# One-pass attention on a graph: the links of a group's join one step further apart, eleven pairs between product and weighing, a ring of 15 one-hots

## The chip, the cores and the metric

One core of a Trainium2 chip runs the whole program as one launch. The metric is the device time in microseconds (us), the median of three runs. Below, one profiled execution is read; its times are microseconds from the start of its span, unless they are marked ns.

## What is computed

Four graph layers, each followed by a residual sum and a layer norm, over 3125 nodes with 256 features and 53125 edges. The edges are sorted by destination. The change touches the second layer alone, attention with 8 heads of 32:

```python
q = (nfeat @ Wq.T).reshape(n, HEADS, HEAD_DIM) / SCALING
k = (nfeat @ Wk.T).reshape(n, HEADS, HEAD_DIM)
v = (nfeat @ Wv.T).reshape(n, HEADS, HEAD_DIM)
attn = jnp.einsum('ehd,ehd->eh', k[src], q[dst]) + attn_bias
m = jax.ops.segment_max(attn, dst, num_segments=n)
a = jnp.exp(attn - m[dst])
a = a / jax.ops.segment_sum(a, dst, num_segments=n)[dst]
out = jax.ops.segment_sum(v[src] * a[:, :, None], dst, num_segments=n)
return out.reshape(n, FEAT) @ Wo.T
```

## The kernel before

Edges lie in 464 tiles of up to 128, each belonging to one block of 128 destination nodes. Attention goes over them once. Two tiles are a pair (232 pairs, `NP`), eight pairs a group (29, `GROUPS`; `GP` = 8, `GRP` = 16 tiles). Each engine runs a written-out list of steps s, one pair advancing per step, and works through its list strictly in order. Semaphores alone tie the lists together.

What happens to a pair u:

- GpSimd gathers the key and value rows of its edges' sources (L512, two gathers a pair) into a ring of 14 pairs, `kvr`. A slot is free when the pair 14 earlier has been weighed (`a_weigh`).
- ScalarE makes its one-hots of destinations (`pair_onehots`, L730 and L733) in a ring of `OHR` = 14 in `S`, three steps ahead; the ring's slot is free when the pair 14 earlier has been summed (`a_sum`).
- TensorE turns the one-hots (`pair_turn`, L1059 and L1060), ScalarE copies them (`pair_turned`, L740), TensorE picks the queries of the destinations with them (`pair_pick`, L1068 and L1069, one step ahead).
- VectorE multiplies keys and queries (`pair_product`, L1549) and sums by head (`pair_score`, L1559).
- `LAG` = 10 steps later VectorE weighs the values with the shares (`pair_weigh`, L1651), ScalarE puts the types beside them (`pair_tail`, L749), TensorE sums both tiles over the destinations (`pair_sum`, L1078 and L1079; it waits for weighing and tail), and one step later VectorE adds the sum to the block's accumulator (`pair_add`, L1671).

Between product and weighing of a group lies its join: maxima over the edges of a node, also where a node's edges run over tiles and groups, and the exponentials. Its links, in order, with r the step after the group's last product (`r = s % 8`, group `g = s // 8 - 1`):

1. VectorE adds the bias (`group_scores`, L1567), TensorE turns the scores (`turn_scores`, L1091), VectorE runs two scans (`tile_maxima`, L1594 to L1598), TensorE orders the ends by head (`ends_by_head`, L1097): r = 0.
2. VectorE carries maxima over tiles (`group_carries`, L1606 to L1622), TensorE spreads them (`carries_out`, L1102), VectorE runs two more scans and subtracts (`group_shares`, L1628 to L1640), ScalarE takes the exponentials (`exponentials`, L759), TensorE turns them (`turn_shares`, L1107), ScalarE copies them out (`shares_out`, L765): r = 1.
3. TensorE and ScalarE make the factor by which what a node has so far is rescaled (`rescale`, L1112; `rescale_out`, L771): r = 2.

The group's first weighing (at r = 2) waits for `share`, its first addition for `Fs`. In step s TensorE's list is: turn(s+2), pick(s+1), the join's links of this r, sum(s-LAG). So the links stand ahead of the sum. VectorE's list is: group_scores at r = 0, product(s), carries at r = 1, score(s), maxima at r = 0, group_shares at r = 1, weigh(s-LAG), add(s-LAG-1). ScalarE's is: turned(s+1), one-hots(s+3), tail(s-LAG), and then at r = 1 the factors, exponentials and shares_out. SyncE loads parts of X back after weighing number 224 and after the last rescaling product.

The tables in the tail of the arena (`spare`) take the room of a part of X that lies in DRAM in this stage.

Of the kernel before, what the change touches and what calls it, by code (L numbers as in the profile page):

```python
# [5 lines left out]
F32 = mybir.dt.float32  # L6
I32 = mybir.dt.int32
# [3 lines left out]
ACT = mybir.ActivationFunctionType  # L11
# [3 lines left out]
P = 128  # L15
# [8 lines left out]
AHEAD = WIN * U  # L24
GRP = 16
SLOTS_KV = 28
LAG = 10
GT = 5
GW = GT * P
GH = GW // 2  # L30
# [92 lines left out]
def gnn_kernel(nc, x, src, dst, edge_attr, edge_type, edge_weight, w0, b0, wq, wk, wv, wo, rel,  # L123
# [13 lines left out]
    N, D = x.shape  # L137
    E, H = edge_attr.shape
# [3 lines left out]
    NB = -(-N // P)  # L142
# [5 lines left out]
    NP = T // 2  # L148
    GROUPS = T // GRP
# [24 lines left out]
    with ExitStack() as ctx:  # L174
        def sb(name, shape, dt=F32):
            return ctx.enter_context(nc.sbuf_tensor(name, shape, dt))
# [12 lines left out]
        ACCW = D + H + NREL  # L189
        acc = sb("acc", [P, NB * ACCW])  # L190
        Q = sb("Q", [P, NB * D])
        S = sb("S", [P, T * H])
        rec = sb("rec", [P, T * RECW], I32)
        recf = rec[:, :].bitcast(F32)
        rec3 = rec[:, :].rearrange("p (t c) -> p t c", c=RECW)
# [44 lines left out]
        iota_f = sb("iota_f", [P, 512])  # L240
        dstl = sb("dstl", [P, T])

        rows4 = sb("rows4", [1, 4 * T], I32)
        bs_row = [rows4[:, 0:T], rows4[:, T:2 * T]]
        as_row = [rows4[:, 2 * T:3 * T], rows4[:, 3 * T:4 * T]]
        b_first = rows4[:, T:T + T2]
# [46 lines left out]
        flags = spare[:, 6 * P:6 * P + 2 * FW].rearrange("p (a n) -> p a n", a=2)  # L293
        ohn = spare[0:H, 6 * P + 2 * FW:7 * P + 2 * FW]
        dg = spare[:, 7 * P + 2 * FW:8 * P + 2 * FW]
        assert X_CUT > 0 and SLOTS_KV * KW + 8 * P + 2 * FW <= NG_ROWS + 2 * NWT * P + NB * D
        raw = A[:, :]
        ms1, ms = AT[:, 0, :], AT[:, 1, :]
        apart = posi[0:H, 0:T + 1].bitcast(F32)
# [7 lines left out]
        HMT = triP[0:H, :]  # L307
        mask16 = sb("mask16", [P, GRP])
        neg16 = sb("neg16", [P, GRP])
        Dm = sb("Dm", [P, 2, GRP])  # L310
        fe = sb("fe", [P, 2, GRP])
        far = sb("far", [P, 2])
        cr = sb("cr", [H, 2 * (GRP + 1)])
        cy = sb("cy", [H, 2, GRP])
        Ml = sb("Ml", [H, 2])
        hs = sb("hs", [H, 4])
        rF = sb("rF", [H, H])
        Fs = sb("Fs", [P, H])
        OHR = SLOTS_KV // 2
        ohr = S[:, 0:OHR * 2 * P].rearrange("p (u j n) -> p u j n", j=2, n=P)  # L320
        by_group = S[0:H, OHR * 2 * P:OHR * 2 * P + 4 * GROUPS].rearrange("p (k g) -> p k g", k=4)
        ncont, nF0, brk = by_group[:, 0, :], by_group[:, 1, :], by_group[:, 2:4, :]
        assert OHR * 2 * P + 4 * GROUPS <= T * H
        ohTr = oh[:, :, :].rearrange("p (u j) n -> p u (j n)", j=2)
        tabs_ = ohT[:, :, :].rearrange("p (u j) n -> p u j n", j=2)
        prod_row = gru[0:1, 0:T]
# [42 lines left out]
        def s_(name):  # L369
            if name not in block_sems:  # L370
                block_sems[name] = sem(name)
            return block_sems[name]
# [266 lines left out]
        def _(act):  # L639
# [84 lines left out]
                act.copy(WO[c], WT[:, c, WCOL["wo"]:WCOL["wo"] + D]).then_inc(s_("wo_kept"), 1)  # L724

            def pair_onehots(u):
                if u >= OHR:
                    act.wait_ge(s_("a_sum"), u - OHR + 1)
                for j in range(2):
                    act.activation(tabs_[:, u % 2, j], iota_f[:, 0:P], ACT.Abs, bias=dstl[:, 2 * u + j:2 * u + j + 1],  # L730
                                   scale=-1.0).then_inc(s_("a_abs"), 1)
                act.wait_ge(s_("a_abs"), 2 * u + 2)
                act.activation(ohr[:, u % OHR], tabs_[:, u % 2], ACT.Relu, bias=ones[:, 0:1], scale=-1.0  # L733
                               ).then_inc(s_("a_oh"), 1)

            def pair_turned(u):
# [14 lines left out]
            def factors(g):  # L751
                joined_to(act, "gap", g + 1)
                act.activation(hs[:, 2:3], hs[:, 1:2], ACT.Exp, scale=ncont[:, g:g + 1]).then_inc(j_sem["fac"], 1)

            def exponentials(g):
                joined_to(act, "diff", g + 1)
                if g > 0:
                    joined_to(act, "eT", g)
                act.activation(es[:, :], sT[:, :], ACT.Exp).then_inc(j_sem["e"], 1)  # L759

            def shares_out(g):
                joined_to(act, "eT", g + 1)
                if g > 1:
                    act.wait_ge(s_("a_weigh"), (g - 1) * GP)
                act.copy(shares[:, g % 2], PS[7][:, 0:P].rearrange("p (t h) -> p t h", h=H)).then_inc(j_sem["share"], 1)  # L765
# [20 lines left out]
            for s in range(-3, NP + LAG + 2):  # L786
                g, r = s // GP - 1, s % GP
                joined = 0 <= g < GROUPS
                if s + 1 >= 0 and s + 1 < NP:
                    pair_turned(s + 1)  # L790
                if s + 3 < NP:
                    pair_onehots(s + 3)
                if r == 3 and 0 <= g + 1 < GROUPS:
                    nodes_in(g + 1)
                if r == 5 and 0 <= g + 1 < GROUPS:
                    nodes_out(g + 1)
                if 0 <= s - LAG < NP:
                    pair_tail(s - LAG)
                if joined and r == 1:
                    factors(g)  # L800
                    exponentials(g)
                    shares_out(g)
                if joined and r == 2:
                    rescale_out(g)

            def n2_turned(b, r, turn):
# [89 lines left out]
        def _(pe):  # L896
# [158 lines left out]
            def pair_turn(u):  # L1055
                pe.wait_ge(s_("a_oh"), u + 1)
                if u > 1:
                    pe.wait_ge(s_("a_ohT"), u - 1)
                pe.transpose(PS[u % 2][:, 0:P], ohr[:, u % OHR, 0], ident[:, :])  # L1059
                pe.transpose(PS[u % 2][:, P:2 * P], ohr[:, u % OHR, 1], ident[:, :]).then_inc(s_("a_turn"), 1)  # L1060

            def pair_pick(u):
                tile = tiles.at(2 * u, 2 * u % U)
# [8 lines left out]
            def pair_sum(v):  # L1072
                pe.wait_ge(s_("a_weigh"), v + 1)
                pe.wait_ge(s_("a_tail"), v + 1)
                if v > 1:
                    pe.wait_ge(s_("a_add"), v - 1)
                ps = PS[4 + v % 2][:, 0:WW]
                pe.matmul(ps, ohr[:, v % OHR, 0], sums_in[:, v % 2, 0], start=True, stop=False)  # L1078
                pe.matmul(ps, ohr[:, v % OHR, 1], sums_in[:, v % 2, 1], start=False, stop=True  # L1079
                          ).then_inc(s_("a_sum"), 1)  # L1080

            def turn_nodes(g):
# [5 lines left out]
            def turn_scores(g):  # L1088
                joined_to(pe, "sg", g + 1)
                joined_to(pe, "nodes", g + 1)  # L1090
                pe.transpose(PS[6][:, 0:P], sg[:, :], ident[:, :]).then_inc(j_sem["T"], 1)  # L1091

            def ends_by_head(g):
                joined_to(pe, "D", g + 1)
                if g > 0:
                    joined_to(pe, "Fs", g)
                pe.matmul(PS[7][0:H, 0:2 * GRP], HM[:, :], Dm[:, :, :].rearrange("p a t -> p (a t)"),  # L1097
                          start=True, stop=True).then_inc(j_sem["J"], 1)

            def carries_out(g):  # L1100
                joined_to(pe, "gap", g + 1)
                pe.matmul(PS[7][:, 0:2 * GRP], HMT[:, :], cy[:, :, :].rearrange("p a t -> p (a t)"),  # L1102
                          start=True, stop=True).then_inc(j_sem["far"], 1)

            def turn_shares(g):
                joined_to(pe, "e", g + 1)
                pe.transpose(PS[7][:, 0:P], es[:, :], ident[:, :]).then_inc(j_sem["eT"], 1)  # L1107
# [5 lines left out]

            for s in range(-2, NP + LAG):
                g, r = s // GP - 1, s % GP
                joined = 0 <= g < GROUPS
                if s + 2 < NP:
                    pair_turn(s + 2)
                if s + 1 >= 0 and s + 1 < NP:
                    pair_pick(s + 1)  # L1120
                if r == 4 and 0 <= g + 1 < GROUPS:
                    turn_nodes(g + 1)
                if joined and r == 0:
                    turn_scores(g)
                    ends_by_head(g)
                if joined and r == 1:
                    carries_out(g)
                    turn_shares(g)
                if joined and r == 2:
                    rescale(g)  # L1130
                if s - LAG >= 0:
                    pair_sum(s - LAG)

            def n2_wo(b, r, turn):
                pe.wait_ge(s_("n2_aTc"), b + 1)
# [150 lines left out]
        def _(dve):  # L1286
# [388 lines left out]
            for s in range(NP + LAG + 1):  # L1675
                g, r = s // GP - 1, s % GP
                joined = 0 <= g < GROUPS
                if r == 5 and 0 <= g + 1 < GROUPS:
                    group_types(g + 1)
                if r == 7 and 0 <= g + 1 < GROUPS:  # L1680
                    run_flags(g + 1)
                if joined and r == 0:
                    group_scores(g)
                if s < NP:
                    pair_product(s)
                if joined and r == 1:
                    group_carries(g)
                if s < NP:
                    pair_score(s)
                if joined and r == 0:  # L1690
                    tile_maxima(g)
                if joined and r == 1:
                    group_shares(g)
                if 0 <= s - LAG < NP:
                    pair_weigh(s - LAG)
                if s - LAG - 1 >= 0:
                    pair_add(s - LAG - 1)

            dve.wait_ge(s_("a_add"), NP)
            dve.wait_ge(s_("x_back"), 32)  # L1700
# [173 lines left out]
```

## Time and profile before

| | |
|---|---|
| median of 3 runs | 3347.66 us (3346.36 to 3348.42) |
| the profiled execution | 3346.67 us |
| its span | 3345.0 us |
| TensorE busy in the span | 77% |
| VectorE | 58% |
| GpSimd | 39% |
| ScalarE | 28% |
| attention in the span | about 1212 to 2032 us |

The span is the time between the first and the last instruction. Each engine's busy share is a mean over stages with different work. A row of the timeline gives start, duration, engine, line and operation, and in brackets how long the engine had stood before it and which instruction ended that. A product of float32 on TensorE is two passes, hence "x2". Durations of TensorE overlap: the next one starts before the first has ended.

### The profile page before, as it was taken

How to read it: one execution, taken by the hardware profiler on the slowest of the kernel's cores; microseconds unless marked ns; L12 is line 12 of the kernel's file. 1: busy time of each engine (PE TensorE's matmuls, PEld its weight loads, DVE VectorE, ACT ScalarE, POOL GpSimd, SP SyncE). 2: the span in 40 equal slices, each digit the busy share in tenths (PEclk: the TensorE clock that was granted, in tenths of full speed). 3: DMA queues.
4: the chain of work that ended last, by engine and by line, in shares of the span. 5: the costliest groups of instructions: out<-in, count | busy, mean ns of one | idle time of the engine just before them, and what ended most of it. 6: DMA issues, size and time to landing. Idle time of an engine off the chain costs nothing.

```text
span 3345.0 us, 48467 instructions
## 1 busy us (share of the span) xinstructions
PE 2567.2 (77%) x10109; PEld 1609.4 (48%) x10111; DVE 1950.6 (58%) x5629; ACT 944.1 (28%) x2558; POOL 1292.7 (39%) x1595
## 2 busy tenths in 40 slices
PE   1057777775997877777777776777769999989998
PEld 1034444343775655555555554323336665446654
DVE  5856666764664348888888887777760004550003
ACT  1012222221001345555555541355520003550000
POOL 0747777776552045555555540000002220003443
PEclk7568878888998989999999996677889998999998
DMA  3044432223883156666655561133324541007886
GB/s 108 0 121 108 111 106 96 101 97 114 259 258 118 49 167 158 159 158 160 158 157 158 159 146 74 56 125 124 127 91 143 148 141 55 1 1 231 264 280 221
DMA packets 311980, 443.78 MB, mean 133 GB/s; under 512 B 178514, under 2 KB 217392, under 8 KB 310998
## 3 DMA queue, kind: packets, MB, share of 16 engines
q0 software_dynamic: 100144, 332.85, 33.0%
q1 hardware_dynamic: 207640, 105.25, 11.4%
q10 hardware_dynamic: 3982, 3.24, 0.3%
q8 instruction: 84, 1.38, 0.2%
q14 instruction: 130, 1.06, 0.1%
HBM read 326.29 MB, written 121.27 MB: 134 GB/s over the span
## 4 chain that ended last, share of the span: by engine, by line
PE 46%; DVE 20%; issue 11%; DMA 10%; POOL 8%; ACT 4%; SPq 2%; DVEq 0%; POOLq 0%; ACTq 0%
PE PSA L981 16%; DMA tab_m<-arena,posi 6%; POOL tab_m L484 5%; PE PSA L1078 5%; PE PSA L1079 4%; DVE S L1760 4%; PE PSA L1068 3%; PE PSA L1069 3%; PE PSA L936 3%; PE PSA L961 3%; DMA arena<-tab_m 2%; PE PSA L1184 2%; DVE S L1761 2%; PE PSA L1186 1%; DVE work L1651 1%
## 5 line engine op out<-in xcount | busy, mean ns | idle before, releaser
L527 POOL DMA_DIRECT2D arena<-tab_A x375 | 201.4, 537 | 1085.7 <-PE PSA L981 618.6
L512 POOL DMA_INDIRECT arena<-tab_kv,srci x464 | 438.7, 945 | 368.2 <-DVE work L1651 266.5
L484 POOL DMA_INDIRECT tab_m<-arena,posi x464 | 452.5, 975 | 181.0 <-issue 94.3
L1008 PE MATMUL PSA<-arena,ohT 128*128 x928 | 361.8, 481 | 44.0 <-DVE arena L1431 25.3
L1431 DVE TENSOR_SCALAR arena<-PSA,rec 128x256 f32<-128x256 f32 x464 | 223.9, 483 | 174.1 <-DMA tab_m<-arena,posi 161.8
L673 ACT COPY ohT<-PSA 128x128 f32<-128x128 f32 x464 | 123.0, 265 | 626.5 <-PE PSA L999 619.3
L981 PE MATMUL PSA<-arena 128*128 128x384 f32 x1000 | 274.6, 438 | 6.8 <-DMA arena<-tab_A 6.8
L981 PE MATMUL PSA<-arena,Q 128*128 128x384 f32 (+1 forms) x1000 | 276.9, 436 | 2.6 <-DMA arena<-tab_A 1.3
L1184 PE MATMUL PSA<-S 128*128 128x320 bf16 x544 | 204.5, 376 | 95.8 <-DVE S L1761 58.8
L1760 DVE TENSOR_SCALAR S<-gru,cells 128x640 bf16<-128x640 f16 x544 | 209.7, 386 | 79.4 <-PE PSA L1186 76.8
L1078 PE MATMUL PSA<-work,S 128*128 128x280 f32 x464 | 182.0, 476 | 88.1 <-issue 59.8
L961 PE MATMUL PSA<-arena,oh 128*128 128x256 f32 x896 | 209.9, 387 | 50.5 <-DVE oh L1456 48.0
L730 ACT ACTIVATE ohT<-iota_f,dstl 128x128 f32<-128x128 f32 x464 | 160.9, 394 | 286.1 <-PE PSA L1079 282.4
L999 PE MATMUL PSA<-ident,oh 128*128 128x128 f32 x464 | 157.8, 340 | 100.2 <-DVE oh L1412 97.8
L981 PEld LDWEIGHTS PSA<-arena 128*128 128x128 f32 x1000 | 191.5, 192 | 89.1 <-issue 11.0
L1008 PEld LDWEIGHTS PSA<-arena,ohT 128*128 128x128 f32 x928 | 165.7, 223 | 126.3 <-issue 115.2
L981 PEld LDWEIGHTS PSA<-arena,Q 128*128 128x128 f32 (+1 forms) x1000 | 162.7, 165 | 110.7 <-issue 49.0
L961 PEld LDWEIGHTS PSA<-arena,oh 128*128 128x128 f32 x896 | 166.0, 191 | 94.4 <-issue 73.4
L1456 DVE TENSOR_SCALAR oh<-iota_f,arena,offs 128x128 f32<-128x128 f32 x448 | 146.2, 346 | 103.0 <-PE PSA L961 34.4
L1186 PE MATMUL PSA<-S 128*128 128x320 bf16 x544 | 203.9, 375 | 0.0
L1769 DVE RECIPROCAL S<-S 128x512 f32<-128x512 f32 (+1 forms) x7 | 20.2, 2960 | 298.3 <-ACT S L850 298.3
L1549 DVE TENSOR_TENSOR gru<-arena,PSA 128x512 f32<-128x512 f32 x232 | 158.6, 684 | 60.8 <-PE PSA L1069 45.8
(358 smaller groups left out, 4501.4 us busy)
## 6 DMA issues: line engine op xcount, KB each, us to landing
arena<-tab_A POOLq DMA_DIRECT2D x375, 320.0 KB
tab_A<-arena SPq DMA_DIRECT2D x125, 320.0 KB, 2.1
arena<-tab_m SPq DMA_DIRECT2D x224, 129.0 KB, 3.4
arena<-tab_m POOLq DMA_DIRECT2D x224, 129.0 KB
cells<-tab_m SPq DMA_DIRECT2D x544, 1.0 KB
rec<-tab_rec SPq DMA_DIRECT2D x464, 6.5 KB
tab_m<-arena,posi POOLq DMA_INDIRECT x464
arena<-tab_kv,srci POOLq DMA_INDIRECT x464
```

The costliest lines, as they stand in the source:

```text
L484: pool.indirect_dma_start(tab_m[0:E, :], bass.IndirectOffsetOnAxis(ap=posi[:, t:t + 1], axis=0), G[:, t % GR, :MW], None, bounds_check=E - ...
L512: pool.indirect_dma_start(arena[:, slot * KW:(slot + 1) * KW], None, tab_kv, bass.IndirectOffsetOnAxis(ap=srci[:, t:t + 1], axis=0)).then_ ...
L527: pool.dma_start(AB[:, i % NA, :], tab_A[i % NK // NB, i % NB]).then_inc(ab_in[i % NA], 16)
L730: act.activation(tabs_[:, u % 2, j], iota_f[:, 0:P], ACT.Abs, bias=dstl[:, 2 * u + j:2 * u + j + 1], scale=-1.0).then_inc(s_("a_abs"), 1)
L961: pe.matmul(PSA[:, bass.ds(slot, D)], oh[:, r, :], G[:, row, 0:D], start=False, stop=True, skip_group_check=True).then_inc(p0.used, 1)
L981: last = pe.matmul(PS[banks + 2 * c + h][0:w, 0:to - at], of(s), AB[:, i % NA, at:to], start=(s == 0), stop=(s == NB - 1))
L1008: pe.matmul(PS[4 + r % PR][:, 0:D], ohT[:, r % 4, :], X[:, ds(tile * D, D)], start=True, stop=True).then_inc(s_("send_sel"), 1)
L1078: pe.matmul(ps, ohr[:, v % OHR, 0], sums_in[:, v % 2, 0], start=True, stop=False)
L1184: pe.matmul(PSA[:, bass.ds(slot, GH)], ohs[:, t % U, :], ohd[:, t % 4, 0:GH], start=False, stop=True, skip_group_check=True)
L1186: pe.matmul(PSA[:, bass.ds(slot + 512, GH)], ohs[:, t % U, :], ohd[:, t % 4, GH:GW], start=False, stop=True, skip_group_check=True).then_i ...
L1431: dve.tensor_scalar(G[:, r, 0:D], PS[4 + r % PR][:, 0:D], column(recf, t, RECW, R_W), None, ALU.mult).then_inc(pm.added, 1)
L1760: dve.tensor_scalar(ohd[:, r % 4, :], iota_h, pair[:, 1:2], None, ALU.is_equal).then_inc(b_oh, 1)
```

## The change

In steps, a link moves as follows (r before, r after):

| link | before | after |
|---|---|---|
| tile_maxima (VectorE) | 0, ahead of weigh | 0, behind add |
| ends_by_head (TensorE) | 0 | 1 |
| group_carries (VectorE) | 1, ahead of score | 1, behind score |
| carries_out (TensorE) | 1, ahead of the sum | 1, behind the sum |
| group_shares (VectorE) | 1, ahead of weigh | 2, ahead of score |
| exponentials (ScalarE) | 1 | 2 |
| turn_shares (TensorE) | 1, ahead of the sum | 2, behind the sum |
| shares_out (ScalarE) | 1, last | 3, first |
| rescale, rescale_out | 2 | 3 |
| nodes_in, nodes_out, turn_nodes | 3, 5, 4 | 4, 6, 5 |

`LAG` becomes 11, so that a group's first weighing lies at r = 3, and the one-hots get a ring of their own length, `OHN` = 15. The ring of keys and values keeps 14. Some small tables change their place, to make room. The core of the diff:

```diff
-LAG = 10
+LAG = 11
+OHN = 15
-        S = sb("S", [P, T * H])
+        S = sb("S", [P, T * H + P])
-        rows4 = sb("rows4", [1, 4 * T], I32)
+        rows8 = sb("rows8", [H, 4 * T], I32)
+        rows4 = rows8[0:1, :]
-        Dm = sb("Dm", [P, 2, GRP])
-        fe = sb("fe", [P, 2, GRP])
+        small_at = 8 * P + 2 * FW
+        Dm = spare[:, small_at:small_at + 2 * GRP].rearrange("p (a t) -> p a t", a=2)
+        fe = spare[:, small_at + 2 * GRP:small_at + 4 * GRP].rearrange("p (a t) -> p a t", a=2)
-        ohr = S[:, 0:OHR * 2 * P].rearrange("p (u j n) -> p u j n", j=2, n=P)
+        ohr = S[:, 0:OHN * 2 * P].rearrange("p (u j n) -> p u j n", j=2, n=P)
...
-                if u >= OHR:
-                    act.wait_ge(s_("a_sum"), u - OHR + 1)
+                if u >= OHN:
+                    act.wait_ge(s_("a_sum"), u - OHN + 1)
...
+                if joined and r == 3:
+                    shares_out(g)
                 if s + 1 >= 0 and s + 1 < NP:
                     pair_turned(s + 1)
                 if s + 3 < NP:
                     pair_onehots(s + 3)
-                if r == 3 and 0 <= g + 1 < GROUPS:
+                if r == 4 and 0 <= g + 1 < GROUPS:
                     nodes_in(g + 1)
-                if r == 5 and 0 <= g + 1 < GROUPS:
+                if r == 6 and 0 <= g + 1 < GROUPS:
                     nodes_out(g + 1)
                 if 0 <= s - LAG < NP:
                     pair_tail(s - LAG)
                 if joined and r == 1:
                     factors(g)
+                if joined and r == 2:
                     exponentials(g)
-                    shares_out(g)
-                if joined and r == 2:
+                if joined and r == 3:
                     rescale_out(g)
...
-                if r == 4 and 0 <= g + 1 < GROUPS:
+                if r == 5 and 0 <= g + 1 < GROUPS:
                     turn_nodes(g + 1)
                 if joined and r == 0:
                     turn_scores(g)
+                if joined and r == 1:
                     ends_by_head(g)
-                if joined and r == 1:
-                    carries_out(g)
-                    turn_shares(g)
-                if joined and r == 2:
+                if joined and r == 3:
                     rescale(g)
                 if s - LAG >= 0:
                     pair_sum(s - LAG)
+                if joined and r == 1:
+                    carries_out(g)
+                if joined and r == 2:
+                    turn_shares(g)
...
                 if s < NP:
                     pair_product(s)
+                if joined and r == 2:
+                    group_shares(g)
+                if s < NP:
+                    pair_score(s)
                 if joined and r == 1:
                     group_carries(g)
-                if s < NP:
-                    pair_score(s)
-                if joined and r == 0:
-                    tile_maxima(g)
-                if joined and r == 1:
-                    group_shares(g)
                 if 0 <= s - LAG < NP:
                     pair_weigh(s - LAG)
                 if s - LAG - 1 >= 0:
                     pair_add(s - LAG - 1)
+                if joined and r == 0:
+                    tile_maxima(g)
```

## Rows read from the trace of the kernel before

**Rows 1.** Stretches: length; busy us (instructions) by engine, clock, DMA share, GB/s.

```profile
1212.00:2032.00 820.00, 624.94 (x2583) 441.18 (x2583) 686.80 (x1513) 408.75 (x1335) 439.56 (x466) 0.92 0.64 163
...
1622.60:1629.20 6.60, 5.16 (x25) 3.68 (x25) 5.01 (x15) 3.02 (x11) 3.01 (x4) 1.00 0.49 131
1629.20:1631.40 2.20, 0.03 (x1) 0.00 (x0) 1.95 (x7) 0.50 (x2) 0.00 (x0) 1.00 0.62 177
1631.80:1635.00 3.20, 2.72 (x7) 2.10 (x8) 2.95 (x6) 1.09 (x4) 1.90 (x3) 0.50 0.26 68
```

**Rows 2.** Timeline of VectorE: the score addition of two groups, ten groups apart.

```profile
1649.17 0.32 DVE L1567 TENSOR_TENSOR arena<-arena,rec 128x128 f32<-128x128 f32 x1
...
1925.66 0.32 DVE L1567 TENSOR_TENSOR arena<-arena,rec 128x128 f32<-128x128 f32 x1
```

**Rows 3.** Timeline of TensorE through one join, r7 to r1.

```profile
1622.56 0.71 PE L1078 MATMUL PSA<-work,S 128*128 128x280 f32 x2 [0.40 <-issue]
...
1623.58 0.27 PE L1059 MATMUL PSA<-ident,S 128*128 128x128 f32 x1
...
1624.66 0.27 PE L1091 MATMUL PSA<-ident,arena 128*128 128x128 f32 x1
1625.98 0.22 PE L1097 MATMUL PSA<-Dm,HM 128*8 128x32 f32 x2 [1.05 <-DVE Dm L1598]
1626.60 0.74 PE L1078 MATMUL PSA<-work,S 128*128 128x280 f32 x2 [0.39 <-DVE work L1651]
...
1628.82 0.40 PE L1102 MATMUL PSA<-cy,triP 8*128 8x32 f32 x2
1631.44 0.33 PE L1107 MATMUL PSA<-ident,arena 128*128 128x128 f32 x1 [2.21 <-ACT arena L759]
1632.28 1.30 PE L1078 MATMUL PSA<-work,S 128*128 128x280 f32 x2 [0.51 <-DVE work L1651]
```

**Rows 4.** Timeline of ScalarE in the same join.

```profile
1622.26 0.20 ACT L749 COPY work<-KV 128x32 f32<-128x32 f32 x1
...
1623.78 0.69 ACT L730 ACTIVATE ohT<-iota_f,dstl 128x128 f32<-128x128 f32 x2 [1.05 <-PE PSA L1079]
...
1624.92 0.20 ACT L749 COPY work<-KV 128x32 f32<-128x32 f32 x1
...
1631.80 0.27 ACT L765 COPY Y<-PSA 128x128 f32<-128x128 f32 x1 [0.42 <-PE PSA L1107]
1632.14 0.37 ACT L740 COPY oh<-PSA 128x256 f32<-128x256 f32 x1
```

**Rows 5.** Timeline of VectorE in the same join.

```profile
1622.20 0.69 DVE L1549 TENSOR_TENSOR gru<-arena,PSA 128x512 f32<-128x512 f32 x1
1622.92 0.69 DVE L1559 TENSOR_REDUCE arena<-gru 128x16 f32<-128x512 f32 x1
1624.97 0.42 DVE L1594 TENSOR_TENSOR_SCAN A<-arena,PSA 128x128 f32<-128x128 f32 x1 [1.36 <-PE PSA L1091]
...
1625.84 0.70 DVE L1651 TENSOR_TENSOR work<-arena,Y 128x528 f32<-128x528 f32 x1
...
1626.82 0.68 DVE L1549 TENSOR_TENSOR gru<-arena,PSA 128x512 f32<-128x512 f32 x1
1627.42 0.17 DVE L1606 TENSOR_TENSOR cr<-PSA,posi 8x30 f32<-8x30 f32 x1
...
1628.48 0.67 DVE L1559 TENSOR_REDUCE arena<-gru 128x16 f32<-128x512 f32 x1
1629.27 0.19 DVE L1628 TENSOR_TENSOR fe<-PSA,neg 128x32 f32<-128x32 f32 x1
...
1631.51 0.71 DVE L1651 TENSOR_TENSOR work<-arena,Y 128x528 f32<-128x528 f32 x1 [0.16 <-DVE rF L1640]
```

**Rows 6.** GpSimd's second gather of a pair; then, from the chain, one gather's landing.

```profile
1628.07 0.94 POOL L512 DMA_INDIRECT arena<-tab_kv,srci  x1 [0.30 <-issue]
...
1230.55 5.28 DMA arena<-tab_kv,srci
```

More of the change, by code:

```diff
@@ L295, in gnn_kernel @@
         dg = spare[:, 7 * P + 2 * FW:8 * P + 2 * FW]
-        assert X_CUT > 0 and SLOTS_KV * KW + 8 * P + 2 * FW <= NG_ROWS + 2 * NWT * P + NB * D
+        assert X_CUT > 0 and SLOTS_KV * KW + 8 * P + 2 * FW + 6 * GRP <= NG_ROWS + 2 * NWT * P + NB * D
         raw = A[:, :]
@@ L309, in gnn_kernel @@
         neg16 = sb("neg16", [P, GRP])
-        Dm = sb("Dm", [P, 2, GRP])
-        fe = sb("fe", [P, 2, GRP])
+        small_at = 8 * P + 2 * FW
+        Dm = spare[:, small_at:small_at + 2 * GRP].rearrange("p (a t) -> p a t", a=2)
+        fe = spare[:, small_at + 2 * GRP:small_at + 4 * GRP].rearrange("p (a t) -> p a t", a=2)
         far = sb("far", [P, 2])
         cr = sb("cr", [H, 2 * (GRP + 1)])
-        cy = sb("cy", [H, 2, GRP])
+        cy = spare[0:H, small_at + 4 * GRP:small_at + 6 * GRP].rearrange("p (a t) -> p a t", a=2)
         Ml = sb("Ml", [H, 2])
@@ L319, in gnn_kernel @@
         OHR = SLOTS_KV // 2
-        ohr = S[:, 0:OHR * 2 * P].rearrange("p (u j n) -> p u j n", j=2, n=P)
-        by_group = S[0:H, OHR * 2 * P:OHR * 2 * P + 4 * GROUPS].rearrange("p (k g) -> p k g", k=4)
+        ohr = S[:, 0:OHN * 2 * P].rearrange("p (u j n) -> p u j n", j=2, n=P)
+        at_group = T + 2 * T2 + NK
+        by_group = rows8[:, at_group:at_group + 4 * GROUPS].bitcast(F32).rearrange("p (k g) -> p k g", k=4)
         ncont, nF0, brk = by_group[:, 0, :], by_group[:, 1, :], by_group[:, 2:4, :]
-        assert OHR * 2 * P + 4 * GROUPS <= T * H
+        assert OHN * 2 * P <= T * H + P and at_group + 4 * GROUPS <= 4 * T
         ohTr = oh[:, :, :].rearrange("p (u j) n -> p u (j n)", j=2)
@@ L732, in pair_onehots @@
                 act.wait_ge(s_("a_abs"), 2 * u + 2)
-                act.activation(ohr[:, u % OHR], tabs_[:, u % 2], ACT.Relu, bias=ones[:, 0:1], scale=-1.0
+                act.activation(ohr[:, u % OHN], tabs_[:, u % 2], ACT.Relu, bias=ones[:, 0:1], scale=-1.0
                                ).then_inc(s_("a_oh"), 1)
@@ L1058, in pair_turn @@
                     pe.wait_ge(s_("a_ohT"), u - 1)
-                pe.transpose(PS[u % 2][:, 0:P], ohr[:, u % OHR, 0], ident[:, :])
-                pe.transpose(PS[u % 2][:, P:2 * P], ohr[:, u % OHR, 1], ident[:, :]).then_inc(s_("a_turn"), 1)
+                pe.transpose(PS[u % 2][:, 0:P], ohr[:, u % OHN, 0], ident[:, :])
+                pe.transpose(PS[u % 2][:, P:2 * P], ohr[:, u % OHN, 1], ident[:, :]).then_inc(s_("a_turn"), 1)
             def pair_pick(u):
@@ L1077, in pair_sum @@
                 ps = PS[4 + v % 2][:, 0:WW]
-                pe.matmul(ps, ohr[:, v % OHR, 0], sums_in[:, v % 2, 0], start=True, stop=False)
-                pe.matmul(ps, ohr[:, v % OHR, 1], sums_in[:, v % 2, 1], start=False, stop=True
+                pe.matmul(ps, ohr[:, v % OHN, 0], sums_in[:, v % 2, 0], start=True, stop=False)
+                pe.matmul(ps, ohr[:, v % OHN, 1], sums_in[:, v % 2, 1], start=False, stop=True
                           ).then_inc(s_("a_sum"), 1)
```

## The prediction

> **What bounds the kernel now.** I read the page first, for where attention lies, then stretches, then one group's join engine by engine in the timeline. Attention fills 1212 to 2032 us, and no engine fills attention: VectorE is busy 686.8 of 820 us, TensorE 624.9 [rows 1]. So order and waits decide, and they repeat by the group of eight pairs. From one group's score addition (L1567) to that of ten groups later lie 276.5 us, 27.65 a group [rows 2].
>
> Call the eight steps of a group r0 to r7; the join of the group before lies in r0 to r2, the rest is quiet. Set 0 at the weighted sum (L1078) of r7, at 1622.56 [rows 3]. In a quiet step the loop is closed by ScalarE: a sum starts, 1.22 us on ScalarE begins the next one-hots (L730, idle 1.05 until L1079), 1.14 later the tail (L749, 0.20), and 0.10 after that the next sum can start [rows 3, 4]. That is 2.66. VectorE needs less: product to score 0.72, score 0.60 (as the product ahead of L1606), weigh and add 0.98, so 2.30. Its weighing (0.70) ends 2.02 after its product, in r0 at 1.66, one us before the sum at 2.66 would want it [rows 5]. Eight such steps are 21.3; the join costs the other 6.
>
> In the join TensorE stands twice. In r0 it waits 1.05 for the maxima (L1097 <- L1598) and then for the weighing behind them; in r1 it waits 2.21 for the exponentials (L1107 <- L759), because the turn of the shares stands ahead of the sum in its queue; that sum starts at 9.72 [rows 3]. After the second gap the granted clock is 0.50 instead of 1.00, that is 1.2 instead of 2.4 GHz, and the sum's first two passes take 1.30 [rows 1, 3]. After the first gap it stays at 1.00 [rows 1].
>
> **The change part by part.** No instruction is added or taken away in a group, no transfer either; the order changes, and one drain step is added (LAG 11). The tables moved into spare columns, rows8 and the longer S cost nothing by themselves: the same instructions with the same shapes, on buffers whose contents have the same lifetime.
>
> The ring of 15 gives nothing in quiet steps. One-hots(s+3) waited for sum s-11, which TensorE makes in step s-1; now they wait for sum s-12, which at LAG 11 is again made in step s-1. The loop of 2.66 stays.
>
> The join walked in the new order, without a fall of the clock:
> - r0: scores turned at 2.10, maxima from 2.41 for 0.87 as now, but behind weigh and add [rows 3, 5]. The sum waits for nothing of the join: 2.66.
> - r1: product 3.28, score 4.00. TensorE reaches the ends by head 2.10 after its sum, 4.76, done (0.22) 4.98. VectorE's carries start 5.02 and take 1.06 [rows 3, 5]; then weigh, 6.08 to 6.78; sum at 6.84 (now 9.72). TensorE's gap: 4.98 to 6.84, 1.86.
> - r2: carries_out lies behind the sum: 6.84 + 1.02 (L1078 to L1059) + 0.40 = 8.26 [rows 3]. VectorE has its product out at 7.06 and stands until 8.30; group_shares 2.24 [rows 5], score 10.54, weigh 11.14 to 11.84, sum 11.90. TensorE made turns and picks by about 9.4: gap 2.5.
> - r3: the turn of the shares lies behind this sum: 12.92, done 13.25. Behind the wait for it in ScalarE's queue stand now the turned one-hots (L740), the next one-hots and the tail: copy 13.28 (0.36 after the turn), L740 0.34 later for 0.37 [rows 4], one-hots 13.99, tail to 15.33, sum 15.43. VectorE's weighing waits for the copy too, but ends by 14.3 and has slack. Picks wait for L740 to 13.99.
> - r4 to r7: 4 x 2.66, and some 0.2 each for two node copies ahead of a tail (an estimate, under the 0.37 of L740): 11.0.
>
> Sum: 26.4 a group. This is no floor: both gaps remain, of 1.86 and 2.5. The rows show a fall after 2.21 and none after 1.05 with 0.39 more before the sum [rows 1, 3]; 2.5 lies beyond the first, 1.86 between. So I take one fall in most joins, after the gap of r2. Its price: at half speed the picks that start at 13.99 take 1.74 instead of about 0.87, the rescaling 0.52 instead of 0.3 (estimates: L1078's two passes take 1.30 against 0.74 [rows 3]), so sum r3 starts at 16.3 to 16.4 instead of 15.43, and the period is 27.4. If the gap of r1 brings a fall of its own and it lies on the picks of r2, those stretch into the wait that follows, the second gap is shorter, and the group takes 26.4 to 26.7. I take mostly the first with some of the second, 27.3.
>
> The Trainium skill speaks against such a split: "Perfetto Trace Analysis", section Matmul Optimizations, says of the matmul engine that its power follows its utilization and that matmuls should run back-to-back in batches. The trace agrees that standing costs clock (0.50 after 2.21). By that rule each of the two gaps would cost a fall; that is rival C.
>
> The gathers lose a step of lead. A slot is free when its pair is weighed, and the next pair in it is wanted by a product three steps later, before four. A second gather is issued 1.53 after a weighing's end (1628.07 less 1626.54) [rows 5, 6]; the slowest landing with a row took 5.28 from its issue, at the filling of the ring [rows 6]. So at most 6.81 against 3 x 2.66 - 2.02 = 5.96. Below: no product after the first group waits for a gather now, with 8.6 of lead, so landing could be far sooner, and then this costs 0; with engines 0.64 busy over the stretch [rows 1] I take 0, and a stall up to 1.0 is hidden by VectorE's slack. The worst is rival D.
>
> The drain has one step more, between 1.0 (weigh and add 0.98) and 2.7 (a quiet step): 1.3, as no product stands in it [rows 5]. Filling: the first sums come one step later while gathers set the pace: 0, within 2 either way. SP's queue loads X back after weighing 224 and after the last rescaling product; both have as many steps behind them as now or one more, so they are hidden as now.
>
> In all: (27.3 - 27.65) x 28 + 1.3 = -8.5. The profiled execution took 3346.67 for a span of 3345.0, and 3347.66 is the median of the runs; on the median: **3339.2 us**.
>
> **The rivals.**
> A, the forecast: -8.5, own range 3333 to 3347 (27.1 to 27.55 a group).
> B, no costly fall: the gap of r2 breaks up, 26.4 to 26.45 a group: 28 x -1.2 + 1.3 = -32, 3315. For it: the clock stood through 1.44 of gap in r0. Against: 2.5 is longer than the 2.21 that falls each time.
> C, slower: a fall inside r1, on sum and carries_out, and a second one in r3. Sum r1 doubles (1.02 more), carries_out 0.2, all links behind it move; the fall of r3 adds 1.0: 26.4 + 1.2 + 1.0 = 28.6. It decides against the change from one such join in about every other: all joins give 28 x 0.95 + 1.3 = +28, 3375.5; at 28.4, 3370. For it: two gaps where one fell. Against: a slow stretch fills the wait that would bring the next.
> D, gathers bind: each landing as slow as in the filling. Then 6.81 + 2.02 = 8.83 per three steps instead of 7.98, some 1.4 over five quiet steps, less 1.0 of slack: 0.4 x 28 = +11 on A, 3350.
> E, nothing gained: links only move their waits, VectorE's work is the same. 27.65 a group, the drain step on top: 3349. For it: r0 to r2 are paced by VectorE's weighings in the walk too. Against: VectorE still stands some 1.4 us in the join (0.4 before the maxima, 0.4 before the carries, 0.6 before the shares), less than now (1.36 before the maxima alone [rows 5]). The Trainium skill's "Perfetto Trace Analysis", section Identifying the Most-Contended Engine, points here: improve the engine of the highest occupancy. That is VectorE, and the change takes nothing from it: the trace has it at 84% of attention, 686.8 of 820 us.
>
> **How the numbers follow.** A 0.45, B 0.20, C 0.17, D 0.06, E 0.12. A measurement here tells 0.2% (6.7 us) from no change: faster is below 3341.0, slower above 3354.4. A's own range is cut at 3341: 0.28 faster, 0.17 same. Faster 0.28 + 0.20 = 0.48; same 0.17 + 0.06 + 0.12 = 0.35; slower 0.17. The range reaches to B below and past D and E above, and leaves out C: 3314 to 3356.
>
> **What would show it.** After: sums of r0 to r3 some 2.7, 4.2, 5.1 and 3.5 to 4.5 us apart; TensorE idle some 1.9 before the sum of r1 and 2.5 before that of r2, both put down to the weighing (L1651 of before), none to the exponentials; quiet steps still 2.66 with ScalarE idle 1.05 until the sum; L1567 to L1567 27.3. A period of 28 and more with two stretches at 0.50 in a join is C; products with idle put down to the gather is D. Quiet steps under 2.66 would prove the loop wrong.

## The result, and the profile after

The changed kernel took 3389.72 us (median of 4 runs, 3380.09 to 3395.4) against 3348.04 for the kernel before beside it: a ratio of 1.0123, with a 95% interval of 1.0108 to 1.0139. It is slower by 41.7 us; 3339.2 was forecast. The profiled execution took 3390.4 us, its span 3388.8.

In the kernel after, lines stand 6 to 8 further on: L1567, the group's score addition, is L1575, the product L1557, weighing L1659, add L1679, sum L1084 and L1085. First the score addition and the add over the whole stage, in the view by source line: how often, shortest/median/longest in ns, start of the first and of the last. The kernel after:

```profile
L1575 DVE TENSOR_TENSOR arena<-arena,rec x29: 284/320/323, 1235.3 to 2049.0; 128x128 f32<-128x128 f32 x29
L1679 DVE TENSOR_TENSOR acc<-acc,PSA x232: 425/439/448, 1249.6 to 2073.7; 128x280 f32 x116
```

The kernel before, the same two lines:

```profile
L1567 DVE TENSOR_TENSOR arena<-arena,rec x29: 282/319/322, 1237.4 to 2009.3; 128x128 f32<-128x128 f32 x29
L1671 DVE TENSOR_TENSOR acc<-acc,PSA x232: 436/439/448, 1251.3 to 2030.2; 128x280 f32 x116
```

The first group's scores come 2.1 earlier; its 28 successors take 813.7 instead of 771.9, that is 41.8 more; from the last group's scores to the last add it is 24.7 instead of 20.9, so 3.8 more. Sum: +43.5. Nearly all of the loss is in the groups' period.

That period now has two lengths. Stretches of the kernel after, cut at its score additions (columns as in [rows 1]):

```profile
1212.00:2075.00 863.00, 680.20 (x2581) 472.12 (x2581) 683.20 (x1512) 408.06 (x1335) 439.80 (x466) 0.84 0.60 154
1872.70:1902.80 30.10, 25.04 (x89) 17.39 (x89) 23.54 (x53) 14.01 (x47) 15.11 (x16) 0.77 0.52 142
1902.80:1930.70 27.90, 21.15 (x89) 14.75 (x89) 23.47 (x54) 14.03 (x47) 15.13 (x17) 0.94 0.58 159
```

Both groups have the same 89 TensorE instructions, but TensorE is busy 25.04 us in the first and 21.15 in the second, and the granted clock is 0.77 against 0.94. Over the stage it fell from 0.92 [rows 1] to 0.84. Call the first kind a long join and the second a short one. In the whole stage 16 of 27 joins are long, with 29.5 to 30.6 us to the group; nine groups take 27.9, two 28.8. The stretches inside these two groups, first the long join, then the short one:

```profile
1878.00:1881.30 3.30, 1.45 (x8) 0.86 (x8) 2.61 (x9) 0.89 (x5) 0.94 (x1) 1.00 0.35 108
1881.50:1884.70 3.20, 2.39 (x7) 1.48 (x6) 2.73 (x9) 1.36 (x5) 0.94 (x1) 0.50 0.61 169
1885.00:1888.00 3.00, 2.73 (x7) 1.85 (x7) 1.86 (x4) 0.24 (x2) 1.89 (x2) 0.50 0.29 70
1888.30:1891.50 3.20, 3.06 (x7) 2.17 (x8) 1.74 (x4) 1.64 (x6) 1.89 (x2) 0.50 0.55 139
1891.70:1895.00 3.30, 3.30 (x10) 2.39 (x9) 1.99 (x5) 1.74 (x6) 1.86 (x2) 0.50 0.46 120
...
1911.00:1915.40 4.40, 1.93 (x11) 1.20 (x9) 3.36 (x10) 1.62 (x5) 1.20 (x2) 1.00 0.45 123
1915.60:1918.80 3.20, 2.91 (x8) 1.89 (x8) 2.14 (x5) 1.11 (x4) 1.85 (x2) 0.50 0.40 99
1919.00:1922.20 3.20, 3.20 (x16) 2.23 (x14) 2.38 (x6) 1.91 (x7) 1.97 (x3) 1.00 0.56 160
```

The long join runs at 1.2 GHz from r2 through r4, some 14 us; the short one only from the sum of r2 into r3. Timeline of TensorE in the long join, then, from 1910.09 on, in the short one (answering [rows 3]; L1113 is the turn of the shares):

```profile
1880.00 0.74 PE L1084 MATMUL PSA<-work,S 128*128 128x280 f32 x2 [1.85 <-DVE work L1659]
...
1885.27 1.30 PE L1084 MATMUL PSA<-work,S 128*128 128x280 f32 x2 [1.39 <-DVE work L1659]
...
1887.30 0.42 PE L1113 MATMUL PSA<-ident,arena 128*128 128x128 f32 x1
...
1890.96 1.30 PE L1084 MATMUL PSA<-work,S 128*128 128x280 f32 x2
1892.05 1.14 PE L1085 MATMUL PSA<-work,S 128*128 128x280 f32 x2
1892.98 0.42 PE L1065 MATMUL PSA<-ident,S 128*128 128x128 f32 x1
...
1894.27 0.98 PE L1075 MATMUL PSA<-Q,oh 128*128 x2
1895.09 0.64 PE L1084 MATMUL PSA<-work,S 128*128 128x280 f32 x2
...
1910.09 0.74 PE L1084 MATMUL PSA<-work,S 128*128 128x280 f32 x2 [1.85 <-DVE work L1659]
...
1915.34 1.16 PE L1084 MATMUL PSA<-work,S 128*128 128x280 f32 x2 [2.47 <-DVE work L1659]
...
1917.23 0.42 PE L1113 MATMUL PSA<-ident,arena 128*128 128x128 f32 x1
...
1920.00 0.74 PE L1084 MATMUL PSA<-work,S 128*128 128x280 f32 x2
...
1922.89 0.71 PE L1084 MATMUL PSA<-work,S 128*128 128x280 f32 x2 [0.59 <-issue]
```

The two gaps are where they were forecast: 1.85 ahead of the sum of r1, 2.47 ahead of that of r2, both ended by the weighing. In the long join the second gap shows 1.39, because the picks before it ran at half speed into it; the sum of r2 comes at the same distance (5.27 and 5.25). Then they part: from the sum of r2 to that of r4 it is 9.82 us in the long join and 7.55 in the short one. In r4 of the long join TensorE works without standing from 1890.96 to 1895.09: at half speed a step of sum, turns and picks takes it 4.13 us, where the same step takes 2.89 in the short join (1920.00 to 1922.89). In that step it has become the bound.

### The profile page after: what moved, and what is told of

It is laid out like the page before. It is cut to its first block, busy times and chain, and to the rows that moved or that the text cites. A ratio compares the mean times of both kernels' runs of the same rounds, so it can differ in the third digit from the quotient of the medians.

```text
span 3388.8 us, 48468 instructions
## 1 busy us (share of the span) xinstructions
PE 2625.8 (77%) x10110; PEld 1657.7 (49%) x10111; DVE 1944.5 (57%) x5629; ACT 944.1 (28%) x2558; POOL 1294.4 (38%) x1595
## 4 chain that ended last, share of the span: by engine, by line
PE 46%; DVE 21%; issue 11%; POOL 9%; DMA 7%; ACT 4%; SPq 1%; DVEq 1%; POOLq 0%; ACTq 0%
PE PSA L987 16%; POOL tab_m L488 6%; PE PSA L1084 5%; DMA tab_m<-arena,posi 5%; DVE S L1768 4%; PE PSA L1085 4%; PE PSA L1074 3%; PE PSA L942 3%; PE PSA L1075 3%; PE PSA L967 2%; PE PSA L1192 2%; DVE oh L1464 2%; DVE S L1769 2%; DMA arena<-tab_m 2%; DVE work L1659 1%
## 5 line engine op out<-in xcount | busy, mean ns | idle before, releaser
L1014 PE MATMUL PSA<-arena,ohT 128*128 x928 | 375.0, 497 | 49.1 <-ACT ohT L677 24.5
L1084 PE MATMUL PSA<-work,S 128*128 128x280 f32 x464 | 190.9, 497 | 160.8 <-DVE work L1659 112.6
L1014 PEld LDWEIGHTS PSA<-arena,ohT 128*128 128x128 f32 x928 | 177.5, 238 | 131.2 <-issue 122.3
L1557 DVE TENSOR_TENSOR gru<-arena,PSA 128x512 f32<-128x512 f32 x232 | 158.0, 681 | 65.0 <-PE PSA L1075 53.5
```

The costliest lines, as they stand in the source:

```text
L1014: pe.matmul(PS[4 + r % PR][:, 0:D], ohT[:, r % 4, :], X[:, ds(tile * D, D)], start=True, stop=True).then_inc(s_("send_sel"), 1)
L1084: pe.matmul(ps, ohr[:, v % OHN, 0], sums_in[:, v % 2, 0], start=True, stop=False)
```

## The experiments

"Products that nobody reads" below are TensorE products into columns of PSUM that the sum doesn't use, put into its queue to keep it busy. The period of each kernel is worked out from its score addition between about 1310 and 1940 us (of before_fill_ring15 up to 1905 us, ahead of the stage's last group).

| kernel | median us | ratio to before, 95% | us a group |
|---|---|---|---|
| before | 3346 to 3350 | 1 | 27.62 |
| after | 3389.7 | 1.0123 (1.0108 to 1.0139) | 29.26 |
| after_fill | 3332.7 | 0.9956 (0.9943 to 0.9970) | 26.71 |
| after_fill_quiet | 3413.5 | 1.0189 (1.0167 to 1.0211) | 30.04 |
| after_fill_r1 | 3390.3 | 1.0135 (1.0118 to 1.0152) | 29.27 |
| after_fill_r2 | 3342.3 | 0.9986 (0.9974 to 0.9997) | 27.21 |
| after_fill_r2x2 | 3343.8 | 0.9984 (0.9971 to 0.9997) | 27.35 |
| lag11_old | 3351.3 | 1.0011 (1.0000 to 1.0021) | 27.64 |
| before_fill | 3307.7 | 0.9876 (0.9856 to 0.9896) | 26.07 |
| before_fill_r1 | 3312.7 | 0.9896 (0.9879 to 0.9912) | 26.08 |
| ring15 | 3301.6 | 0.9871 (0.9852 to 0.9890) | 26.05 |
| before_fill_ring15 | 3269.2 | 0.9764 (0.9744 to 0.9785) | 24.49 |

Five of the rows behind the last column (period = last less first start, over one less than the count). After:

```profile
L1575 DVE TENSOR_TENSOR arena<-arena,rec x22: 284/320/323, 1316.2 to 1930.7; 128x128 f32<-128x128 f32 x22
```
The same view of after_fill:

```profile
L1585 DVE TENSOR_TENSOR arena<-arena,rec x24: 285/319/322, 1317.0 to 1931.4; 128x128 f32<-128x128 f32 x24
```
Of before_fill:

```profile
L1577 DVE TENSOR_TENSOR arena<-arena,rec x24: 282/285/289, 1314.5 to 1914.2; 128x128 f32<-128x128 f32 x24
```
Of ring15:

```profile
L1571 DVE TENSOR_TENSOR arena<-arena,rec x24: 282/284/289, 1315.4 to 1914.6; 128x128 f32<-128x128 f32 x24
```
Of before_fill_ring15:

```profile
L1581 DVE TENSOR_TENSOR arena<-arena,rec x25: 282/284/286, 1313.0 to 1900.7; 128x128 f32<-128x128 f32 x25
```

### Is it the clock? after_fill, after_fill_quiet

```diff
+            FILLERS = {1: 3, 2: 4}
+            def fill(n, v):
+                if v > 1:
+                    pe.wait_ge(s_("a_add"), v - 1)
+                for _ in range(n):
+                    pe.matmul(PS[4 + v % 2][:, WW:512], ident[:, :], iota_f[:, WW:512], start=True, stop=True)
...
+                if joined and LAG <= s < NP and r in FILLERS:
+                    fill(FILLERS[r], s - LAG)
                 if s - LAG >= 0:
                     pair_sum(s - LAG)
```

The control, after_fill_quiet, has the same code with one such product in each of r4 to r7 instead (`{4: 1, 5: 1, 6: 1, 7: 1}`): more work for TensorE, but none in a gap.

> The changed kernel with products that nobody reads put into TensorE's two gaps of each join: three (some 0.39 us each) ahead of the sum of r1, four ahead of that of r2; nothing else. Clock theory (the loss is TensorE at half speed after these gaps): the clock stays at 1.00 through the joins, a group takes 26.4 to 26.7 us instead of 29.2, and the time falls by some 75 us to 3305 to 3330. Order theory (the new order's waits are the loss, the clock a mere symptom): the gaps' ends don't move, 3385 to 3395 or more, since work was only added.

> Control: the changed kernel with one unread product in each of the steps r4 to r7, ahead of the sum, none in the gaps of r1 and r2. Clock theory: the gaps are as they were, so 3380 to 3400. If any added work on TensorE kept the clock up, wherever it lies, this would give what the fillers in the gaps give, 3305 to 3330.

Filling both gaps took 57 us off the changed kernel, though it adds work; the time lies just above the 3305 to 3330 expected of the clock theory. The clock stood at full speed, and the sums of r1 to r4 show what a join costs without a fall. Stretch 1300 to 1950, then the timeline of one join of after_fill (x8 are four unread products of two passes each):

```profile
1300.00:1950.00 650.00, 550.09 (x2505) 400.52 (x2503) 571.07 (x1266) 340.29 (x1120) 367.57 (x390) 1.00 0.64 163
...
1885.11 0.74 PE L1084 MATMUL PSA<-work,S 128*128 128x280 f32 x2 [0.48 <-DVE work L1669]
...
1887.72 1.73 PE L1126 MATMUL PSA<-iota_f,ident 128*128 128x232 f32 x8
1890.71 0.74 PE L1084 MATMUL PSA<-work,S 128*128 128x280 f32 x2 [1.26 <-DVE work L1669]
...
1891.76 0.27 PE L1113 MATMUL PSA<-ident,arena 128*128 128x128 f32 x1
...
1894.11 0.74 PE L1084 MATMUL PSA<-work,S 128*128 128x280 f32 x2
...
1897.00 0.71 PE L1084 MATMUL PSA<-work,S 128*128 128x280 f32 x2 [0.59 <-issue]
```

From the sum of r2 to that of r4 it is 6.29 us here, against 7.55 in a short join and 9.82 in a long one of the kernel after: a fall costs 1.26 or 3.53. The sums of r1 and r2 come no sooner than in the kernel after: in both kernels the second follows the first after 5.25 in most joins and after some 5.6 in the others, as in the one shown here. So the products themselves cost nothing there, and what they win, they win by the clock. In the control a group came out longer (30.04) and the time rose by 24 us, above the 3380 to 3400 expected. Its short joins still take 27.9 to 28.2; but more of its joins are long, and its product of r4 stands in the low stretch of these, where TensorE is the bound already. So it is not the extra products as such that help, but where they stand.

### The lag and the ring alone: lag11_old

```diff
-LAG = 10
+LAG = 11
+OHN = 15
...
                     turn_scores(g)
                     ends_by_head(g)
```

Lag, ring and moved tables of the change, but the links in the old order.

> Only LAG 11, the ring of 15 and the moved tables; all links of the join stay where they were in the kernel before. Clock theory: TensorE's gaps are those of before, so the time is that of before with one drain step, 3346 to 3354. Lag theory (the loss comes from the longer lag: a step of lead less for the gathers, or the ring): it comes with the lag alone, 3380 to 3395.

3351.34 us, 1.0011: no more than 0.2% from the kernel before. The tables, the ring and the eleventh pair cost nothing, and bring nothing when taken together; the loss comes with the new order.

### The kernel before with its gaps filled: before_fill, before_fill_r1

```diff
                     turn_scores(g)
+                    if LAG <= s < NP:
+                        fill(2, s - LAG)
                     ends_by_head(g)
...
                     carries_out(g)
+                    if LAG <= s < NP:
+                        fill(4, s - LAG)
                     turn_shares(g)
```

before_fill_r1 has the second insertion alone.

> The kernel before with the same kind of unread products in its own gaps: two ahead of the ends by head of r0, four ahead of the turn of the shares of r1. Clock theory: the one fall in each join goes, a group takes 26.1 us instead of 27.65, 28 groups 43 us, so 3300 to 3315. Order theory: 3348 or slightly more.

> The kernel before with products that nobody reads in its gap of r1 alone (four, ahead of the turn of the shares). Both gaps filled gave 3307.7 us and 26.07 a group, so the fall in its join costs 1.58, not 1.0. If the gap of r1 alone brings that fall: 26.1 a group again, 3303 to 3313 us. Rival (the gap of r0, 1.05 and 0.39, brings one as soon as it is the only one): 26.6 to 27.6 a group, 3322 to 3348 us.

Both come to 26.07 or 26.08 us a group. So the gap of r0 (1.05 and 0.39 [rows 3]) is harmless, the fall after the 2.21 of r1 is the only one, and it costs 27.62 - 26.08 = 1.54 a group, not 1.0. And the old order without a fall, 26.07, is shorter than the new order without one, 26.71. So the loss of 1.64 a group (29.26 less 27.62) has two parts: 0.64 is the new order's own, without any fall, and 1.0 its dearer falls (2.55 a group, 29.26 less 26.71, against 1.54).

### Which gap of the new order? after_fill_r1, after_fill_r2, after_fill_r2x2

The code of after_fill with `{1: 3}`, with `{2: 4}` and with `{2: 2}`.

> The changed kernel with products that nobody reads in the first gap of the join alone (three, ahead of the sum of r1; with three in r1 and four in r2 it took 3332.7 us at 26.6 a group). Theory (the 1.85 us gap of r1 starts the long falls): the clock holds to the gap of r2, one short fall of some 3.4 us lies in r3, no stretch of 10 us and more; 27.7 to 28.0 a group in every group, 3348 to 3362 us. Rival (the longer gap of r2 starts them, that of r1 is harmless): nearly nothing is won, stretches of 10 us and more stay, 29 to 29.5 a group, 3380 to 3395 us.

> The changed kernel with products that nobody reads in the second gap of the join alone (four, ahead of the sum of r2). Theory (the gap of r1 starts the long falls, that of r2 keeps them going): falls still begin after the gap of r1 in about every other join, but end after one stretch of some 3.4 us, since the next gap is filled; 26.8 to 28.0 a group, 3335 to 3362 us. Rival (the gap of r2 alone matters): no low stretch in a join, 26.6 a group, 3330 to 3336 us.

> The changed kernel with two products that nobody reads ahead of the sum of r2 instead of four; the gap of r1 stays open. Four took 3342.3 us and left falls of 3.4 us on r2 in about half of the joins, whose price may be the unread products' own at half speed. If the long falls come from the length of r2's gap (2.5 us, cut here to some 1.7): no stretch of 10 us, and the falls on r2 cost less than with four: 26.6 to 27.2 a group, 3325 to 3341 us. Rival (a gap of 1.7 us in r2 is still long enough): falls after the gap of r2 come back, 27.5 to 29.3 a group, 3346 to 3390 us.

My theory, that the gap of r1 starts the long falls, fell. With that gap filled the time is the same as without (3390.3 and 3389.7). Stretches of after_fill_r1, same places as above:

```profile
1881.50:1884.70 3.20, 1.25 (x7) 0.80 (x6) 2.77 (x9) 1.35 (x5) 0.94 (x1) 1.00 0.63 169
1885.00:1888.00 3.00, 2.77 (x7) 1.85 (x7) 1.82 (x4) 0.28 (x2) 1.90 (x2) 0.50 0.30 76
...
1891.70:1895.00 3.30, 3.30 (x10) 2.39 (x9) 1.95 (x5) 1.78 (x6) 1.90 (x2) 0.50 0.49 119
```

The low stretch over the picks of r2 is gone (1.00 where the kernel after had 0.50), TensorE is busy 1.25 there instead of 2.39, and nothing is won: those picks had only stretched into the wait behind them. What costs begins after the gap of r2 and is unchanged. With the gap of r2 filled instead, between 1310 and 1940 us no low stretch begins at the sum of r2 or behind it, none reaches 10 us (the longest, once, is 7.6), and the period is 27.21. This run alone would have fitted the theory (26.8 to 28.0); after_fill_r1 does not. The period is not the 26.71 of both filled, since in about half of the joins a fall still follows the gap of r1. Timeline of one such join of after_fill_r2:

```profile
1755.04 1.20 PE L1084 MATMUL PSA<-work,S 128*128 128x280 f32 x2 [1.85 <-DVE work L1669]
1756.03 1.14 PE L1085 MATMUL PSA<-work,S 128*128 128x280 f32 x2
1757.10 0.63 PE L1108 MATMUL PSA<-arena,triP 8*128 8x32 f32 x2
...
1761.44 0.74 PE L1084 MATMUL PSA<-work,S 128*128 128x280 f32 x2 [0.48 <-DVE work L1669]
```

Here it lies on the sum of r1 and on carries_out (L1108), for which VectorE's group_shares wait; sum to sum takes 6.40, where the short join above has 5.25. This is the place that rival C named. Two products instead of four (after_fill_r2x2) gave the same time. Where the fall lies on the sum of r1, sum to sum takes 6.2 to 6.6 with two products as with four (but for one join with 7.4), so their own length at half speed is not what costs there. Of the 22 joins of after_fill_r2x2 between 1313 and 1914 us five again had a fall in r3, after the shortened gap. Its 27.35 lies between the two expectations, as near to one as to the other: the shortened gap still brings falls, but in fewer joins.

### The quiet loop: ring15, before_fill_ring15

The kernel before with LAG 10 and all links where they were, and the change's ring of 15 and tables:

```diff
+OHN = 15
...
-                if u >= OHR:
-                    act.wait_ge(s_("a_sum"), u - OHR + 1)
+                if u >= OHN:
+                    act.wait_ge(s_("a_sum"), u - OHN + 1)
```

before_fill_ring15 adds the insertions of before_fill.

> The kernel before with the one-hots' ring of 15 and the moved tables, its links and its 10 pairs as before. The next one-hots then wait for a sum made one step earlier. If the loop of 2.66 (sum, one-hots, tail, sum) paces the quiet steps as the prediction says: it opens, quiet steps fall towards VectorE's 2.3 to 2.65, 0.3 to 1.5 us a group, 3305 to 3342 us, unless shorter steps make the falls of the clock longer. Rival (VectorE or the queue of TensorE paces quiet steps, the loop only looks closed): 27.65 a group, 3345 to 3351 us.

> The same ring of 15 on top of the kernel before with products that nobody reads in its two gaps (3307.7 us, 26.07 a group, quiet steps of 2.62 to 2.82), so that the clock can't fall in a join. If the loop of 2.66 paces quiet steps: 24.6 to 25.7 a group, 3268 to 3298 us. Rival (it does not): 26.0 to 26.1, 3303 to 3312 us.

The loop of 2.66 was there, and the ring opens it. Timeline of ScalarE in a quiet step of before:

```profile
1647.05 0.36 ACT L740 COPY oh<-PSA 128x256 f32<-128x256 f32 x1
1648.46 0.69 ACT L730 ACTIVATE ohT<-iota_f,dstl 128x128 f32<-128x128 f32 x2 [1.05 <-PE PSA L1079]
```
The same of ring15:

```profile
1647.45 0.37 ACT L744 COPY oh<-PSA 128x256 f32<-128x256 f32 x1 [0.61 <-PE PSA L1064]
1647.72 0.69 ACT L734 ACTIVATE ohT<-iota_f,dstl 128x128 f32<-128x128 f32 x2
```

Before, ScalarE stood 1.05 ahead of the one-hots until the sum was done; now they follow the copy ahead of them at once, and ScalarE waits for the turn (L1064) instead. This is worth 1.57 us a group with the falls still in it (26.05), and 1.58 without (24.49), more than either run was expected to give (0.3 to 1.5, and 24.6 at the least). The two gains add: 3269.2 us, 2.36% under the kernel before and 3.5% under the changed one. VectorE is then nearly always at work. Stretch 1300 to 1950 of before:

```profile
1300.00:1950.00 650.00, 500.90 (x2092) 355.18 (x2092) 554.93 (x1218) 330.14 (x1084) 356.19 (x377) 0.93 0.63 158
```
The same of before_fill_ring15:

```profile
1300.00:1950.00 650.00, 580.05 (x2617) 420.03 (x2616) 602.91 (x1362) 353.37 (x1182) 403.39 (x405) 0.99 0.68 176
```

It is busy 602.91 of 650 us, 93%, instead of 85%. The Trainium skill's "Perfetto Trace Analysis", section Identifying the Most-Contended Engine, says to improve the engine of the highest occupancy first. In attention VectorE was that all along, by the trace (84% before, TensorE 76% [rows 1]), and 2.36% came without touching its work, from what made it wait. Whether less work for it would pay at 93% was not tried.

## Why the prediction was wrong

- **The bound, and the walk without a fall: right.** For the sums of r0, r1 and r2, distances of 2.66, 4.18 and 5.06 from the one before were forecast; the kernel after has 2.66, 4.28 and 5.25. The gaps (1.86 and 2.5 forecast) are 1.85 and 2.47. The group without falls came to 26.71 in after_fill, 26.4 forecast. That quiet steps are paced by the loop of 2.66 is shown by ring15, which opens it.
- **The gap of r1: half right.** If a fall there "lies on the picks of r2", these were to "stretch into the wait that follows"; so they did, and after_fill_r1 shows that this costs nothing. But the shorter second gap was then to bring no fall, 26.4 to 26.7 a group; in the kernel after, the groups in whose joins this happened took 29.5 to 30.4.
- **The price of the fall after the gap of r2: the step that failed.** The prediction took one such fall in most joins and 0.9 to 1.0 us for it: the picks and the rescaling of r3 at half speed, nothing else. It put two things at nothing. First, the sum of r2, with which the low stretch was to begin, stands ahead of the turn of the shares, and the walk left it at full speed: 1.02 from that sum to that turn. Measured: 1.05 in after_fill, 2.03 in the long join, 1.89 in the short one. The whole of r3 hangs on that turn, so the sum of r3 came 4.66 behind that of r2 in the short join and 5.69 in the long one, where 3.5 to 4.5 was forecast and after_fill has 3.40. Second, the fall was to be over within r3; in the long join it lasts through r4, where the step takes 4.13 instead of 2.89. Together a fall costs 1.26 or 3.53, and over all joins 2.55 on average. The forecast of 27.3 had 0.9 for it (27.3 less 26.4); 28 times the difference of 1.65 is 46 us, of a miss of 50.5. That 1.26 lies near the forecast 1.0 is in part luck: 0.84 of it lie between the sum of r2 and the turn, where the forecast had nothing.
- **The length of the fall could be seen before.** In the kernel before, the low stretch of [rows 1] is short, 3.2 us, but every tenth group has a longer one. Stretches of before: two groups, the second with the longer fall, then the inside of that fall:

```profile
1622.60:1649.90 27.30, 20.91 (x89) 14.88 (x90) 23.55 (x53) 14.08 (x47) 15.07 (x17) 0.94 0.59 159
1649.90:1678.80 28.90, 22.52 (x89) 15.90 (x90) 23.77 (x53) 14.01 (x47) 15.10 (x17) 0.88 0.55 150
...
1659.10:1665.80 6.70, 6.18 (x15) 4.45 (x16) 4.91 (x9) 2.38 (x8) 3.79 (x4) 0.50 0.51 131
```

  The longer fall makes its group 1.6 us longer than the one ahead of it, and the prediction didn't price that.
- **What was not asked: the old order without its fall.** The forecast set a walk without a fall, and a price for one, against 27.65 measured with a fall in it. At its own price of 1.0 the old order would take 26.65 without a fall, and the walk's 26.4 would be a gain. Measured without falls, the old order takes 26.07 and the new one 26.71: by itself the new order is longer by 0.64.
- **Rival C: its sign right, its mechanism half.** "Two gaps where one fell" is so, and its 28.6 a group still lies below the measured 29.26. But in the kernel after the fall of r1 lay on the picks and was free; the price came from the fall behind the gap of r2. What was held against it, "a slow stretch fills the wait that would bring the next", did not come true: in the long joins the clock fell behind the first gap and stayed low through the second and on through r4.
- **The ring at LAG 11: right.** It "gives nothing in quiet steps", and lag11_old has the period of before. What the prediction did not ask is what the ring gives at LAG 10: 1.57 a group. The longer lag used up the one step of freedom that the ring had made.
- **Gathers (D): out.** No product of the kernel after waits for a gather; VectorE's products wait for picks (L1075) alone. Waits of the stretch 1260 to 2000 (engine, line, releaser: us in total, times, longest):

```profile
PE PSA L1084 <- DVE work L1659: 99.2, 51, 2.8
DVE gru L1557 <- PE PSA L1075: 47.8, 41, 1.4
```

- **Smaller terms.** The drain cost 3.8 instead of 1.3; no run took it apart. The filling was put at 0 and came 2.1 earlier. The walk was 0.3 a group too short, some 9 us, which is in part offset by a short first group.

What decides between the long and the short fall isn't settled. In the trace of the kernel after, most low stretches that began ahead of the sum of r2 stayed low through r4, and most that began with it ended in r3; two long ones that began with it speak against a rule. So does after_fill_r1: there every low stretch begins with the sum of r2 or later, and 12 of the 21 groups between 1310 and 1940 us take over 29 us, as many as in the kernel after.

## What to carry to other kernels

Where TensorE stands in a fixed place of a loop, compare orders with the falls of the clock taken out of both, and price a fall from its first instruction on, by all that the next link waits for, and by the steps that it can cover, each at TensorE's own time at half speed (4.13 us here for a step of 2.89). Before links are moved, try products that nobody reads in the gap: four of them took some 35 us off the kernel before. And of a longer ring, ask whether a longer lag spends it: the ring alone was worth 45 us here.

## What the runs showed of the hardware

After a standing of 1.85 us the clock fell to 1.2 GHz in about half of the joins of after_fill_r2; where TensorE stood 1.05 and 0.39 with work between, as before_fill_r1 still does, the clock was 1.00 from 1300 to 1950 us. TensorE can stay at 1.2 GHz while it hardly stands: in the long join it was busy 3.06 of 3.20 us and then 3.30 of 3.30 at 0.50. Seven unread products of some 0.4 us in every join kept the clock at 1.00 (after_fill). The Trainium skill's "Perfetto Trace Analysis", section Matmul Optimizations, asks that matmuls run back-to-back in batches; the trace agrees, with 1.00 in after_fill against 0.84 in the kernel after (1300 to 1950 us), and shows that matmuls of no use serve for it.
